# One projection for keys and queries, keys masked by DMA, and a new order on every engine, in an eight-core attention and MLP kernel

### What does this kernel compute?

```python
emb = tables[jnp.arange(F), Xi] * Xv
att = emb
for l in range(L):                                  # L = 3
    qkv = att @ Wqkv[l].T + bqkv[l]                 # q, k, v, split in 4 heads
    scores = q @ k.T / sqrt(16);  attn = softmax(scores)
    o = (attn @ v) @ Wo[l].T + bo[l]
    o = relu(o + relu(att @ Wr.T + br))
    att = layer_norm(o, gamma, beta)
att_logit = att.reshape(B, -1) @ Wf + bf
h = relu(emb.reshape(B, -1) @ W1 + b1)              # 2048 -> 1024
h = relu(h @ W2 + b2)                               # 1024 -> 512
return att_logit + h @ Wd + bd
```

### What was edited?

It keeps the eight tiles, the 24 items in the same order and the MLP. What it alters:

- Keys and queries of one group come from one 64-row matmul: partitions 0 to 63 are one half of the array's rows, 64 to 127 the other. The result holds keys in one half of the partitions and queries in the other.
- The four masked copies of the keys are made by 8 small DMAs a stage, into a buffer that was cleared once.
- The residual is clipped at -br in one VectorE step, so the addition of br and the ScalarE relu are gone; br goes into the output bias. The variance step is gone: the square is scaled, and an extra column holds epsilon.
- GpSimd gathers five tiles up front, and tiles 5, 6 and 7 during stages 4, 5 and 6, two at a time between its other steps.
- The reload of the embeddings comes in four pieces, in stages 8 to 11. The order of the steps on every engine is new, and so are some of the PSUM banks.

```diff
 # gpsimd
+            def gathers(m, part):
+                first = RB * PROLOGUE + GATHERS_A_STAGE * (m - GATHER0) + 2 * part
+                if m >= GATHER0 and first < RB * NT:
+                    gather(first)
+                    gather(first + 1)
...
-            def mask_keys(m):
-
-                pool.wait_ge(S["k_ready"], m + 1)
-                pool.wait_ge(S["s_done1"], m - 1)
-                for h in range(H):
-                    last = pool.tensor_scalar(kh[m % 2][:, :, h, :], kt[:].rearrange("p (a f) -> p a f", f=F),
-                                              hmask[:, h:h + 1], 1.0, ALU.mult, ALU.mult)
-                last.then_inc(S["kh_ready"], 1)
...
             def stages(m):
...
+                gathers(m, 0)
+                for n in at(m - 4):
+                    pool.wait_ge(S["sqs_ready"], n + 1)
+                    if n >= 1:
+                        pool.wait_ge(S["xn_ready"], n)
+                    pool.tensor_tensor(rstd[:], sqs[:], mhalf[:], ALU.pow).then_inc(S["rstd_ready"], 1)
+                gathers(m, 1)
+                if GATHER0 <= m < GATHER0 + NT - PROLOGUE:
+                    pause(RB * (PROLOGUE - 1) // 2 + 2 * (m - GATHER0))
+                gathers(m, 2)
+                for c in returned_at(m):
+                    if c in TURNED_BACK:
+                        i = item_of(c) % XB
+                        pool.wait_ge(S["x_ready"], X_COUNT[c])
+                        pool.tensor_tensor(xl[:, i, :], x[:, i, :], xh[:, i, :], ALU.subtract).then_inc(S["xl_ready"], 1)
...
+            for c in range(RB):
+                gather(c)
+            for c in range(RB, RB * PROLOGUE, 2):
+                pause(c // 2 - RB // 2)
+                gather(c)
+                gather(c + 1)
 # sync
+            def move_keys(n):
...
+                for g in range(G):
+                    sp.wait_ge(S["kq_ready"], G * n + g + 1)
+                    for h in range(H):
+                        src = E * (1 - g) + HD * h
+                        dst = E * g + HD * h
+                        sp.dma_start(kh[i][dst:dst + HD, h, :, :].rearrange("p a f -> p (a f)"),
+                                     kq[i][src:src + HD, g, :]).then_inc(k_moved[i], 16)
 # scalar
-                    act.activation(rows[:], rows[:], ACT.Relu).then_inc(S["r_max"], 1)
...
+                for g in range(G):
+                    act.activation(kq[n % 2][:, g, :], bank[g][:, :], ACT.Identity, bias=kq_bias[:, layer(n), g:g + 1],
+                                   scale=kq_cols[:, L, g:g + 1]).then_inc(S["kq_ready"], 1)
 # vector
+            def clip_residual(n):
+
+                rows = r[n % 4]
+                dve.wait_ge(S["vr_done"], n + 1)
+                for a in range(2):
+                    dve.tensor_tensor(rows[:, 2 * a:2 * a + 2, :],
+                                      bank[2 + a][:, :].rearrange("p (a c) -> p a c", a=2)[:, :, P:2 * P],
+                                      nbr_b[:].rearrange("p (o c) -> p o c", o=1).to_broadcast([P, 2, P]),
+                                      ALU.max).then_inc(S["r_max"], 1)
...
             def stages(m):
...
+                for n in at(m - 3):
+                    denominators(n)
+                    normalize(n)
+                for n in at(m - 5):
+                    normalized(n)
+                for n in at(m - 4):
+                    output_relu(n)
+                    output_mean(n)
+                    center(n)
+                for n in at(m):
+                    clip_residual(n)
...
                     dve.wait_ge(S["sq_ready"], n + 1)
...
+                    dve.tensor_reduce(sqs[:], sq[:], AX.X, ALU.add).then_inc(S["sqs_ready"], 1)
...
+                for n in at(m - 1):
+                    maximum(n, 0)
+                    subtract(n, 0)
+                for n in at(m - 3):
+                    output_sum(n)
+                for n in at(m - 1):
+                    maximum(n, 1)
+                    subtract(n, 1)
...
+                for c in input_at(m):
+                    if awaited(c):
+                        scale_embeddings(ITEMS[c[1]][0])
+                        lower_x(c)
 # tensor
+            def keys_and_queries(n, m):
...
+                for g in range(G):
+                    pe.matmul(bank[g][:, :], wh[half[g], KQ, l, :], xh[half[g], i, :], start=True, stop=False)
+                for g in range(G):
+                    pe.matmul(bank[g][:, :], wl[half[g], KQ, l, :], xh[half[g], i, :], start=False, stop=False)
+                pe.wait_ge(*low_part(x_of(n)))
+                for g in range(G):
+                    last = pe.matmul(bank[g][:, :], wh[half[g], KQ, l, :], xl[half[g], i, :], start=False, stop=True)
...
+                for n in at(m):
+                    keys_and_queries(n, m)
+                for n in at(m - 2):
+                    turn_probabilities(n)
+                for n in at(m):
+                    values_and_residual(n, m)
...
+                for n in at(m - 3):
+                    turn_output(n, m)
                 for c in returned_at(m):
...
+                    turn_x(c, m)
+                for n in at(m - 1):
+                    scores(n)
...
+                for n in at(m - 3):
+                    output_projection(n)
...
+                for n in at(m - 2):
+                    weighted_values(n)
```

More of the change, by code:

```diff
@@ L35 @@
 RB = G * PQ
-SLOTS = NT * L
-STAGES = SLOTS + 5
 XB = 4
-EARLY = 5
 VC = E + H
 EPS = 1e-5
+ROOT = 1.0 / float(E) ** 0.5
 SCALE = 1.0 / float(HD) ** 0.5
+ORDER = "0a 1a 2a 3a 4a 5a 6a 7a 0b 1b 2b 3b 4b 5b 6b 7b 0c 1c 2c 3c 4c 5c 6c 7c".split()
+ITEMS = [(int(s[0]), "abc".index(s[1])) for s in ORDER if s != "-"]
+START = [m for m, s in enumerate(ORDER) if s != "-"]
+SLOTS = len(ITEMS)
+LAST = START[-1]
+STAGES = LAST + 6
+ITEM_AT = {m: n for n, m in enumerate(START)}
+NEXT = [ITEMS.index((t, l + 1)) if l + 1 < L else None for t, l in ITEMS]
+SOURCE = [ITEMS.index((t, l - 1)) if l else None for t, l in ITEMS]
+FINALS = [n for n in range(SLOTS) if NEXT[n] is None]
+LAST_IN = max(m for m, n in ITEM_AT.items() if SOURCE[n] is None)
+AWAITED = tuple(range(1, NT))
+TURN_IN = {t: t - 1 for t in range(NT)}
+EARLY = 3
 KC = F * E // P
@@ L50, with at, inputs_until, entered @@
 UB = 4
-MLP0 = SLOTS
+MLP0 = LAST + 1
 UNITS_A_STAGE = 4
-ET0 = 12
+RELOAD = LAST_IN + 1
+ET0 = RELOAD + 1
+PIECES = 4
 ET_FILLS = KC // 2
-RELOAD = 10
-PACED = 1
-QC, KCOL, VCOL, RC, OC = (i * P for i in range(5))
+KQ, VR, OUT = 0, slice(1, 3), 3
 NCOL = 3 * L + 2 + F
 GAM, BET, WF = 3 * L, 3 * L + 1, 3 * L + 2
+GATHERS_A_STAGE = 8
+GATHER0 = 4
+PROLOGUE = 5
+def at(m):
+    return [ITEM_AT[m]] if m in ITEM_AT else []
+def inputs_until(m):
+    return max([X_COUNT[c] for c in TURNED_IN if c in X_ORDER[:sum(len(x_at(k)) for k in range(-1, m + 1))]], default=0)
+def entered(m):
+    return sum(1 for s in START if s <= m)
 def returned_at(m):
-    return [m + 3] if 0 <= m - 5 < SLOTS else []
+    return [("returned", n) for n in at(m - 5)]
 def input_at(m):
-    return [m + 1] if 0 <= m + 1 < NT else []
+    here = [("input", n) for n in range(SLOTS) if SOURCE[n] is None and turned_in_at(n) == m]
+    return [c for c in here if not awaited(c)] + [c for c in here if awaited(c)]
+def turned_in_at(n):
+    return TURN_IN.get(ITEMS[n][0], START[n] - 2)
+def awaited(c):
+    return ITEMS[c[1]][0] in AWAITED
 def x_at(m):
     return returned_at(m) + input_at(m)
-def input_last(m):
-    return bool(input_at(m) and returned_at(m))
 X_ORDER = [c for m in range(-1, STAGES) for c in x_at(m)]
 X_COUNT = {c: i + 1 for i, c in enumerate(X_ORDER)}
+TURNED_IN = [c for c in X_ORDER if c[0] == "input"]
+TURNED_BACK = [c for c in X_ORDER if c[0] == "returned" and NEXT[c[1]] is not None]
+def x_of(n):
+    return ("input", n) if SOURCE[n] is None else ("returned", SOURCE[n])
+def item_of(c):
+    return c[1] if c[0] == "input" else NEXT[c[1]]
 def units_at(m):
@@ L144, in build @@
         xl = sb("xl", [P, XB, TOK], F32R, front)
-        kh = [sb(f"kh{i}", [P, PAIRS, H, F], F32, front) for i in range(2)]
+        kh = [sb(f"kh{i}", [P, H, PAIRS, F], F32, front) for i in range(2)]
     uh = sb("uh", [P, UB, UC, P], F32R)
@@ L189, in build, with layer, low_part, biased_residual @@
     gathered = [sem(f"gathered{t}") for t in range(NT)]
+    rows_loaded = [sem(f"rows_loaded{i}") for i in range(PIECES)]
     raw_loaded = [sem(f"raw_loaded{i}") for i in range(UB)]
+    k_moved = [sem(f"k_moved{i}") for i in range(2)]
     v_stored = [sem(f"v_stored{i}") for i in range(2)]
-    v_loaded = [sem(f"v_loaded{i}") for i in range(3)]
+    v_loaded = [sem(f"v_loaded{i}") for i in range(2)]
+    def layer(n):
+        return ITEMS[n][1]
+    def low_part(c):
+        return (S["xl_in_ready"], TURNED_IN.index(c) + 1) if c[0] == "input" else (S["xl_ready"], TURNED_BACK.index(c) + 1)
+    def biased_residual(n):
+        return (S["rb_first_ready"], n + 1) if n < EARLY else (S["rb_ready"], n - EARLY + 1)
     def lowered(u):
```

(230 more changed lines are left out.)

511 lines of the change are left out of this document (190 added, 321 removed).

### Where does the old version spend its time?

How to read it: one execution, slowest core, us unless ns; L and a number is a source line. 1 busy time by engine, 2 the same in 40 slices (tenths; PEclk the granted TensorE clock), 3 DMA queues, 4 the chain that set the end, 5 groups by cost and what they waited for, 6 DMA issues and landing times.

```text
span 389.8 us, 11321 instructions; the slowest of 8 cores (385.7 to 389.8 us)
## 1 busy us (share of the span) xinstructions
PE 322.8 (83%) x4648; PEld 279.8 (72%) x4648; DVE 281.2 (72%) x516; ACT 225.7 (58%) x375; POOL 260.9 (67%) x242
## 2 busy tenths in 40 slices
PE   0245488786768999999899999999999999999794
PEld 0234376565556988777787888778888899999784
DVE  2335245472849788888888888889899998678761
ACT  1726356564244677777777777877776745443410
POOL 4888888888896477777667777666766982634100
PEclk9986559699695799999999999999999999999899
DMA  3514324332120211295212111111111436244200
GB/s 65 89 21 99 75 53 96 80 69 78 40 69 20 64 56 57 58 308 206 85 43 65 35 56 56 44 42 56 56 58 56 140 134 211 66 158 146 71 2 0
DMA packets 35187, 31.01 MB, mean 80 GB/s; under 512 B 15808, under 2 KB 28224, under 8 KB 34880
## 3 DMA queue, kind: packets, MB, share of 16 engines
q1 hardware_dynamic: 33088, 28.19, 23.5%
q0 software_dynamic: 2048, 2.10, 3.8%
HBM read 21.89 MB, written 8.39 MB: 78 GB/s over the span
## 4 chain that ended last, share of the span: by engine, by line
DVE 31%; POOL 25%; issue 17%; PE 15%; ACT 9%; DMA 1%; POOLq 0%; DVEq 0%; SPq 0%; ACTq 0%
POOL emb L304 16%; POOL raw L303 7%; DVE cen L612 4%; DVE s L560 4%; ACT v L424 3%; DVE ysum L608 3%; DVE y L599 3%; DVE smax L554 3%; ACT x L379 3%; PE bank L790 3%; DVE xn L702 2%; PE bank L792 2%; PE bank L791 2%; DVE r L638 2%; PE bank L920 2%
## 5 line engine op out<-in xcount | busy, mean ns | idle before, releaser
L318 POOL TENSOR_SCALAR kh<-kt,hmask 128x512 f32<-128x512 f32 x76 | 60.2, 810 | 52.5 <-ACT kt L438 52.5
L304 POOL DMA_INDIRECT emb<-in_tables,xi x64 | 63.6, 994 | 18.9 <-issue 15.0
L341 POOL TENSOR_TENSOR rstd<-var,mhalf 128x8 f32<-128x8 f32 x24 | 39.6, 1651 | 25.6 <-DVE var L677 23.6
L920 PE MATMUL bank<-vbd,pt 128*32 128x68 f32 x1536 | 55.8, 305 | 0.8 <-issue 0.8
L920 PEld LDWEIGHTS bank<-vbd,pt 128*32 128x32 f32 x1536 | 47.5, 123 | 6.4 <-issue 6.3
L385 ACT ACTIVATE pr<-s 128x512 f32<-128x512 f32 x48 | 29.3, 632 | 35.6 <-DVE s L560 34.8
L748 PE MATMUL bank<-xh,wh 128*128 128x512 f32 x48 | 25.2, 526 | 17.2 <-DVE y L599 9.3
L790 PE MATMUL bank<-eth,uh 128*128 128x256 f32 x128 | 37.3, 292 | 0.1
L829 PE MATMUL bank<-kh,q 64*32 64x128 f32 x1536 | 36.6, 297 | 0.2
L702 DVE TENSOR_TENSOR xn<-cen,rstd 128x512 f32<-128x512 f32 x24 | 23.9, 994 | 17.5 <-POOL rstd L341 17.5
L792 PE MATMUL bank<-eth,ul 128*128 128x256 f32 x128 | 36.2, 283 | 0.0
(11 more groups left out here) (94 smaller groups left out, 872.2 us busy)
## 6 DMA issues: line engine op xcount, KB each, us to landing
raw<-in_W SPq DMA_DIRECT2D x20, 512.0 KB, 4.0
v_scratch<-v SPq DMA_DIRECT2D x24, 256.0 KB
vbd<-v_scratch SPq DMA_DIRECT2D x96, 64.0 KB
emb_rows<-emb SPq DMA_DIRECT2D x16, 128.0 KB
emb<-emb_rows SPq DMA_DIRECT2D x1, 2048.0 KB, 11.6
emb<-in_tables,xi POOLq DMA_INDIRECT x64
w<-in_Wall SPq DMA_DIRECT2D x2, 240.0 KB
bo_b<-in_bo SPq DMA_DIRECT2D x2, 96.0 KB
```

The lines of the kernel that those rows point to most:

```text
L304: pool.indirect_dma_start(emb[:, c, :], None, table, bass.IndirectOffsetOnAxis(xi[:, c:c + 1], 0)).then_inc(gathered[t], 16)
L318: last = pool.tensor_scalar(kh[m % 2][:, :, h, :], kt[:].rearrange("p (a f) -> p a f", f=F), hmask[:, h:h + 1], 1.0, ALU.mult, ALU.mult)
L341: pool.tensor_tensor(rstd[:], var[:], mhalf[:], ALU.pow).then_inc(S["rstd_ready"], 1)
L920: last = pe.matmul(bank[6 + a // 2][F * p4:F * p4 + F, c:c + VC], pt[n % 2][:, g, F * pair:F * pair + F], vbd[n % 3][:, p4, :, PQ * g + a] ...
```

### What were the times without the change?

| what | value |
|---|---|
| median of 3 runs | 390.49 us (389.6 to 391.02) |
| profiled execution, slowest core | 391.63 us, span 389.8 us |
| TensorE matmul busy | 322.8 us (83%) |
| VectorE busy | 281.2 us (72%) |
| GpSimd busy | 260.9 us (67%) |
| ScalarE busy | 225.7 us (58%) |
| chain that ended last | VectorE 31%, GpSimd 25%, issue 17%, TensorE 15%, ScalarE 9% |

### What happened to the run time?

Change in run time: +2.0%.

The changed kernel takes 398.25 us as a median of 4 runs, the kernel before 390.05: a ratio of 1.0203, with a 95% interval of 1.0171 to 1.0235. The change makes the kernel about 2% slower.

A forecast was written before the change was run, and what follows sets the result against it. Gathers were taken to set the pace to about stage 6, then a loop over TensorE, VectorE and ScalarE to stage 23. The sum 390.5 + 8 - 14 gave near 385 us, range 371 to 399 us.

The forecast's parts named there:

- The early loss: Stages 4 to 6: six of a tile's eight gathers wait behind GpSimd's power step; stage 7 centring some 8 us later.
- Three terms: Early stages: scaling to residual step 7.2 us, six gathers with two memsets about 9.5, and a start at 70.3 us.
- from the scaling of tile 7 to the centring: Start of stage 7: tile 7 at 134.5 us, centring near 143 us, in place of 135.0 before.
- a term put at nothing: MLP behind the attention stages: keeps TensorE full and stays as it is, with no gain or loss in the sum.
- The steady stages: Stages 7 to 23: 9.3 us a stage, 0.9 less than before, so 14 us gained over 16 stages.
- the loop from probabilities to exponential: Stages 7 to 23: turned probabilities, scores, maximum, subtraction, exponential, next turn; this loop stays long and sets the pace.
- The way to slower that was named: Stages stay at 10.2 us as extra DMAs delay the scores, early loss stands alone: 398 us; slower overall 0.33.
- The sum: Whole kernel: 390.5 us before, plus 8 lost early, minus 14 gained in steady stages, near 385 us.

### Why the time went up where 385 us was forecast

**The main cause.** The changed kernel is slower because its new order makes two engines wait where they did not before, and these waits outweigh what the smaller work saves. The larger one is on GpSimd: six of the eight gathers of tiles 5, 6 and 7 stand behind a power step (the inverse root of the layer norm) that waits for a sum VectorE reaches only after the tile before has been scaled, turned, projected and had its residual clipped. With only those gathers moved ahead of the power step the kernel took 386.3 us instead of 398.3. The second is on TensorE, which in stages 24 to 27 does one unit of the MLP (24 matmuls on one piece of the weights) instead of two before it needs the output of the last attention items: with only that order put back it took 392.2 us. With both it took 373.5 us, 4.7% less than the kernel before (a ratio of 0.9533, 0.9483 to 0.9583). So everything else in the change, taken together, is a gain.

**The early loss: the mechanism was right, its size was not.** The forecast was that tiles 5 to 7 would each be scaled 21.4 us after the one before, and that the centring of stage 7 (the layer norm's subtraction of the mean) would come 8 us later than in the kernel before; measured were 21.9, 24.1 and 24.1 us, and 14.6 us. Three terms were short. From the scaling of a tile to the clip of its residual (held at -br from below) 7.2 us were taken from the kernel before; in stage 5 of the changed kernel it was 104.09 - 94.96 = 9.1 us, the last 1.9 of them a wait for the matmuls of the residual. The six gathers and two memsets were put at 9.5 us; with the 1.28 us subtraction that stands between them, which the sum left out, they took from 107.39 to 117.62, 10.2 us. And tile 4 was scaled 2.7 us later than in the kernel before (73.05 against 70.33). One term was too long and hid part of this: from the scaling of tile 7 to the centring the forecast had 8.5 us, and it took 6.5.

The late tile 4 belongs to cores 4 to 7, which scaled it at 73 to 77 us, against 69.6 to 70.5 on cores 0 to 3 and 69.1 to 70.3 on all eight before. Those cores stand idle for reasons that the profile does not name (ScalarE 16 to 20 us between 36 and 140 us, against 2 to 8 before). The chain of gathers alone is not what spreads the cores: tile 7 was scaled between 137.2 and 145.0 us on the eight (121.7 to 124.2 before), and with the gathers moved ahead still between 113.9 and 134.2. What does stays open, and the metric takes the slowest core.

The Trainium skill, page "DMA: Bandwidth & Descriptors", section "Anatomy of one DMA", says that a DMA engine waits on no semaphore and that the wait is taken on the issuing sequencer before dispatch. The trace fits this and does not test it: the wait of 8.3 us in stage 5 is that of the power step on the issuing engine, and the six gathers behind it in GpSimd's list were issued only after it, from 107.39 to 116.66 us.

**The MLP: a term put at nothing, and the step that failed outright.** The forecast took it that the MLP keeps TensorE full and "stays as it is", since none of its own work was changed, and gave it no term in the sum. But four stages of it run together with the last attention items, and their order was changed. From the first matmul of the first layer to the start of its last took 58.6 us before and 67.3 on the slowest core after; 6.7 us of it is idle time of TensorE, 4.2 of that in three waits for ScalarE's copy of the turned attention output. With the old order put back alone this stretch took 58.2 to 63.2 us on the eight cores, and the kernel 392.2 us, level with the kernel before (1.0010, 0.9966 to 1.0055). The granted clock fell with the waits: from 314.6 to 318.0 us, right after the longest of them (3.5 us), it was 0.62, so for the most part the lower level of 1.2 GHz, and 0.97 over the whole stretch, where the kernel before, full, had 1.00 (2.4 GHz). The eight projection matmuls right after that wait took 1.41 us, against 1.06 in that stage before.

**The steady stages: right in size, wrong in reason.** Forecast were 9.3 us a stage, measured 9.1 (10.2 before), so 18 us gained over 16 stages and not 14. But what sets the stage is not the loop from probabilities to exponential that the forecast held for the limit: between 240 and 280 us TensorE is busy 40.0 of 40 us. It was busy 37.5 of 40 us before, so by these rows its work went from about 9.6 us of a 10.2 us stage to all of 9.1 (an estimate): of the 1.1 us gained about 0.5 is work of TensorE that is gone, and about 0.6 waits that are gone. Whether the new order or the smaller steps of the other engines removed the waits no run tells.

**The way to slower that was named** was that stages stay at 10.2 us because the key DMAs delay the scores, at 398 us. The time came out there, but not by that way: the stages shrank to 9.1 us, and no wait of the scores for the moved keys appears between 170 and 290 us on the slowest core. That the number agrees, and that the measured time lies inside the forecast 371 to 399 us, is luck.

**The sum, on the slowest core of the two profiled executions.** 14.6 us lost by stage 7 (forecast 8), 17.9 us gained to stage 23 (forecast 14), then 9.0 us lost to the end (forecast nothing): 5.7 us more. The medians differ by 8.2 us; one execution of each kernel does not show where the other 2.5 come from. Of the last 9.0 us, 8.7 are the first layer of the MLP; the way to its start was 0.3 us shorter. The second layer came out 4.0 us shorter (13.9 against 17.9 us; before, TensorE waited 2.1 us of it for a VectorE step on the first layer's result) and what follows it 4.6 us longer (11.2 against 6.6). Of these 4.6 us, about 1.6 are a wait of the last sum for a logit step that the new order puts behind the last MLP unit, read from the trace and not tried alone, and 2.7 are the store of the result (6.3 us to landing against 3.6), for which no run shows a cause.

### What carries over to other kernels?

When a stream of loads is spread between compute steps of one engine, look at what each of these steps waits for: a step that waits for the result of the previous load turns a stream into a chain. Here a tile took up to 24.1 us in the chain, and 14.3 and 16.4 us on core 0 with the loads ahead of that step. A new order tuned on the steady stages has to be read again where the pipeline fills and where it drains into other work, for there the engine that was full may need another piece of work ahead of each wait. Less work on an engine need not pay: GpSimd lost 65 us of it here, and the kernel got slower, until two orders were put right.

### What did the runs show of the hardware?

Two half-array matmuls side by side nearly halved the time of the key and query projections. TensorE's timeline at full clock, keys, then the next step, in the kernel before (three matmuls of 512 columns; the queries take three more):

```profile
296.95 0.50 PE L748 MATMUL bank<-xh,wh 128*128 128x512 f32 x1
297.29 0.40 PE L749 MATMUL bank<-xh,wl 128*128 128x512 f32 x1
297.53 0.39 PE L750 MATMUL bank<-xl,wh 128*128 128x512 f32 x1
297.76 0.60 PE L765 MATMUL bank<-ident,xn 128*128 128x128 f32 x4
```

and keys and queries together in the changed kernel:

```profile
203.97 0.50 PE L881 MATMUL bank<-xh,wh 64*128 64x512 f32 x2
204.31 0.40 PE L883 MATMUL bank<-xh,wl 64*128 64x512 f32 x2
204.54 0.40 PE L886 MATMUL bank<-xl,wh 64*128 64x512 f32 x2
204.87 1.09 PE L929 MATMUL bank<-ident,pr 128*128 128x128 f32 x8
```

Three full-array matmuls hold TensorE for 0.81 us, so six for 1.62; six half-array ones, in three pairs, for 0.90: a factor of 1.8. The Trainium skill, page "TensorEngine Tiling (Array Packing)", section "Theoretical Speedup", gives up to 2 for a contraction of 64; the trace agrees, at 1.8.

A VectorE step can take several times its time beside a GpSimd step. In the timeline of the changed kernel, at the start of the MLP:

```profile
304.38 2.83 POOL L395 TENSOR_TENSOR ul<-raw,uh 128x1024 fp32r<-128x1024 f32 x1
304.89 2.60 DVE L683 TENSOR_SCALAR y<-y 128x512 f32<-128x512 f32 x1
```

The clipping of y takes 0.42 us in stages 4 to 7 of the same trace and 2.60 us here, ending just after GpSimd's subtraction. The Trainium skill, page "GPSIMD Engine Reference", section "Specifications", says that the two engines share their interface to on-chip memory and contend for some VectorE steps; these rows are in keeping with it. No run here took the GpSimd step away, so the cause of the stretch is not shown.
